# Last weight tiles of a perceiver layer in smaller pieces, and the last store on another queue

## What was changed

The last eight tiles are now split (`HALVED`): six of them in halves, the second last in quarters, the last in five pieces, of which the last two are the column halves of the last block. Loads, rounding and subtraction follow the pieces. The products of the last tile are written out piece by piece. The third store is issued by ScalarE instead of SyncE.

```diff
--- before.py
+++ after.py
@@ -67,6 +67,7 @@
 
 IDLE_PRODUCTS = 13
 RAW = 10
+HALVED = 8
 SPLIT = 5
 
 
@@ -116,12 +117,12 @@
 
 def pieces(t):
 
-    return BLOCKS if t >= TILES - 2 else 2 if t == TILES - 3 else 1
+    return BLOCKS + 1 if t == TILES - 1 else BLOCKS if t == TILES - 2 else 2 if t >= TILES - HALVED else 1
 
 
 def transfers(t):
 
-    return pieces(t) if t >= TILES - 3 else 1
+    return pieces(t) if t >= TILES - HALVED else 1
 
 
 def pieces_before(t):
@@ -237,8 +238,12 @@
             return slice(h * PAIRS, (h + 1) * PAIRS)
 
         def piece(t, n):
+            if t == TILES - 1:
+
+                last, half = BLOCKS - 1, COLS // 2
+                return (n, slice(0, COLS)) if n < last else (last, slice((n - last) * half, (n - last + 1) * half))
             size = BLOCKS // pieces(t)
-            return slice(n * size, (n + 1) * size)
+            return slice(n * size, (n + 1) * size), slice(0, COLS)
 
         def by_own(ap):
             return ap.rearrange("p i (b t) -> p b i t", b=OWN)
@@ -254,8 +259,8 @@
                     sp.wait_ge(ready, pieces_before(t - RAW + 1))
                 if transfers(t) > 1:
                     for n in range(pieces(t)):
-                        part = piece(t, n)
-                        sp.dma_start(raw[:, t % RAW, part], weights[t, :, part]).then_inc(piece_landed[t, n], 16)
+                        part, cols = piece(t, n)
+                        sp.dma_start(raw[:, t % RAW, part, cols], weights[t, :, part, cols]).then_inc(piece_landed[t, n], 16)
                 else:
                     sp.dma_start(raw[:, t % RAW], weights[t]).then_inc(landed[t % RAW], 16)
 
@@ -266,7 +271,7 @@
             sp.dma_start(bias_raw[0:2 * BIAS_ROWS], biases).then_inc(bias_landed, 16)
             for t in range(C_Q, TILES):
                 load(t)
-            for n, cols in enumerate(OUT_PARTS):
+            for n, cols in enumerate(OUT_PARTS[:-1]):
 
                 sp.wait_ge(res_done, n + 1)
                 sp.dma_start(out[:, cols], res[:, cols]).then_inc(stored, 16)
@@ -330,10 +335,10 @@
 
                     act.wait_ge(used, SPLIT_TILES[split_use(t) - SPLIT] + 1)
                 for n in range(pieces(t)):
-                    part = piece(t, n)
+                    part, cols = piece(t, n)
                     if transfers(t) > 1:
                         act.wait_ge(piece_landed[t, n], 16)
-                    nc.scalar.activation(w_hi[:, slot, part], raw[:, t % RAW, part], ACT.Copy).then_inc(hi_done, 1)
+                    nc.scalar.activation(w_hi[:, slot, part, cols], raw[:, t % RAW, part, cols], ACT.Copy).then_inc(hi_done, 1)
 
             def norm_hi(n, h):
 
@@ -478,6 +483,8 @@
 
                     act.wait_ge(used, TILES)
                 nc.scalar.activation(e16[:, cols], bank_s[:, cols], ACT.Copy).then_inc(e_done, 1)
+            act.wait_ge(res_done, len(OUT_PARTS))
+            nc.scalar.dma_start(out[:, OUT_PARTS[-1]], res[:, OUT_PARTS[-1]]).then_inc(stored, 16)
 
         @block.vector
         def _(dve):
@@ -502,10 +509,10 @@
 
             def lower_piece(t, n):
                 slot = split_use(t) % SPLIT
-                part = piece(t, n)
+                part, cols = piece(t, n)
                 dve.wait_ge(hi_done, pieces_before(t) + n + 1)
-                nc.vector.tensor_tensor(w_lo[:, slot, part], raw[:, t % RAW, part],
-                                        w_hi[:, slot, part].bitcast(F32), ALU.subtract).then_inc(ready, 1)
+                nc.vector.tensor_tensor(w_lo[:, slot, part, cols], raw[:, t % RAW, part, cols],
+                                        w_hi[:, slot, part, cols].bitcast(F32), ALU.subtract).then_inc(ready, 1)
 
             def lower_tile(t):
                 for n in range(pieces(t)):
@@ -970,7 +977,21 @@
 
                     use = T_HIDDEN + j // 2
                     pe.wait_ge(t_taken[use % 2], use // 2 + 1)
-                out_tile(DOWN + j, j, DOWN_TILES - 1, down, hidden.bitcast(F32) if DOWN + j in NATIVE else hidden, biased=True)
+                if j < DOWN_TILES - 1:
+                    out_tile(DOWN + j, j, DOWN_TILES - 1, down, hidden, biased=True)
+
+
+            per, slot = BLOCKS // HALVES, split_use(TILES - 1) % SPLIT
+            for n in range(pieces(TILES - 1)):
+                blk, cols = piece(TILES - 1, n)
+                h, b = divmod(blk, per)
+                pe.wait_ge(ready, pieces_before(TILES - 1) + n + 1)
+                for w in (w_hi, w_lo):
+                    done = nc.tensor.matmul(down[h][:, cols], hidden[:, (DOWN_TILES - 1) * per + b], w[:, slot, blk, cols],
+                                            start=False, stop=w is w_lo and n in (per - 1, BLOCKS))
+                if blk == per - 1:
+                    done.then_inc(first_half, 1)
+            done.then_inc(used, 1)
 
 
 def halves(w):
```

## The computation

```python
x = x + cross_attention(layernorm(x), ctx)      # 16 heads, causal, only Wq, Wkv_expand, Wout
x = x + self_attention(layernorm(x))            # Wq, Wk, Wv, Wo with biases
# ffn: H = 1024, N = 4096
X = layernorm(x).reshape(-1, H).astype(float16)
D = gelu(X @ W0.T + bias0).astype(float16)
E = (D @ W1.T + bias1).astype(float16)
x = x + E
```

## Where the time went without the edit

| what | value |
|---|---|
| time, median of 3 runs | 199.4 us (198.43 to 210.12) |
| time of the profiled execution | 197.32 us |
| its span, slowest core | 195.6 us |
| spans of the eight cores | 193.6 to 195.6 us |
| TensorE, VectorE, ScalarE busy | 173.8, 150.8, 130.0 us |
| weights' queue, share of 16 engines | 94.9% |
| moved, mean rate | 62.22 MB, 318 GB/s |

### Profiler output for the unedited kernel

The page is one execution under the profiler, slowest core; times in us unless marked ns, Lnnn a source line. Parts: engine busy times, 40 slices in busy tenths (PEclk is TensorE's granted clock), DMA queues, the critical chain, the costliest instruction groups (busy, mean ns, idle before and its releaser), DMA issues.

```text
span 195.6 us, 2485 instructions; the slowest of 8 cores (193.6 to 195.6 us)
## 1 busy us (share of the span) xinstructions
PE 173.8 (89%) x990; PEld 126.3 (65%) x990; DVE 150.8 (77%) x124; ACT 130.0 (66%) x120; POOL 7.9 (4%) x18
## 2 busy tenths in 40 slices
PE   0389999999999999999999999999999997566991
PEld 0334476655877887877778877776677765444640
DVE  1470457589589997798998789999899867686793
ACT  2222653499663779587388678989899774748391
POOL 3630000000010000000000010000000000000000
PEclk9999999999999999999999999999999999999999
DMA  6899999999999999999999999999999999999923
GB/s 184 258 325 328 337 367 323 357 325 347 354 345 333 347 355 333 345 343 332 320 318 322 343 350 328 343 337 352 342 345 335 338 355 337 357 309 276 274 96 107
DMA packets 10117, 62.22 MB, mean 318 GB/s; under 512 B 1129, under 2 KB 1513, under 8 KB 3067
## 3 DMA queue, kind: packets, MB, share of 16 engines
q1 hardware_dynamic: 10107, 62.08, 94.9%
HBM read 61.55 MB, written 0.52 MB: 317 GB/s over the span
## 4 chain that ended last, share of the span: by engine, by line
PE 34%; issue 30%; DMA 18%; DVE 11%; ACT 4%; SPq 0%; POOLq 0%; POOL 0%; DVEq 0%
PE accs L690 26%; DMA raw<-in_weights 18%; DVE w_lo L507 8%; PE bank_s L690 5%; ACT w_hi L336 3%; PE bank_t L792 1%; DVE stats L526 1%; DVE res L524 1%; PE accs L815 1%; PE accs L709 1%; DVE halfs L534 1%; PE bank_t L956 0%; PE bank_s L780 0%; PE bank_t L764 0%; ACT flat L358 0%
## 5 line engine op out<-in xcount | busy, mean ns | idle before, releaser
L507 DVE TENSOR_TENSOR w_lo<-raw,w_hi 128x2048 fp32r<-128x2048 f32 (+2 forms) x58 | 116.1, 2031 | 20.6 <-ACT w_hi L336 20.5
L336 ACT ACTIVATE w_hi<-raw 128x2048 fp32r<-128x2048 f32 (+2 forms) x58 | 98.8, 1710 | 24.4 <-DMA raw<-in_weights 17.6
L690 PE MATMUL accs<-w_hi,xT_hi 128*128 128x512 f32 x116 | 46.8, 403 | 0.6 <-DVE w_lo L507 0.6
L690 PE MATMUL accs<-w_lo,xT_hi 128*128 128x512 f32 x116 | 45.3, 391 | 0.0
L690 PE MATMUL bank_s<-w_hi,acts 128*128 128x512 f32 x64 | 26.7, 417 | 7.2 <-DVE w_lo L507 7.1
L690 PE MATMUL accs<-w_hi,acts 128*128 128x512 f32 x104 | 31.0, 397 | 0.0
L690 PEld LDWEIGHTS accs<-w_hi,xT_hi 128*128 128x128 f32 x116 | 21.8, 188 | 6.5 <-issue 1.7
L690 PE MATMUL bank_s<-w_lo,acts 128*128 128x512 f32 x64 | 25.0, 391 | 0.0
L690 PEld LDWEIGHTS accs<-w_lo,xT_hi 128*128 128x128 f32 x116 | 21.8, 188 | 4.2
L690 PEld LDWEIGHTS accs<-w_hi,acts 128*128 128x128 f32 x104 | 19.4, 188 | 4.5 <-issue 0.2
L690 PEld LDWEIGHTS bank_s<-w_hi,acts 128*128 128x128 f32 x64 | 12.0, 187 | 15.2 <-DVE w_lo L507 7.8
(11 more groups left out here) (73 smaller groups left out, 134.2 us busy)
## 6 DMA issues: line engine op xcount, KB each, us to landing
raw<-in_weights SPq DMA_DIRECT2D x55, 1024.0 KB, 18.3
raw<-in_weights SPq DMA_DIRECT2D x8, 256.0 KB, 22.1
raw<-in_weights SPq DMA_DIRECT2D x2, 512.0 KB, 25.9
res<-in_x SPq DMA_DIRECT2D x1, 512.0 KB, 3.5
out<-res SPq DMA_DIRECT2D x1, 256.0 KB, 2.4
out<-res SPq DMA_DIRECT2D x2, 128.0 KB, 2.3
ctx_T<-in_ctxT SPq DMA_DIRECT2D x1, 128.0 KB, 3.3
late<-in_biases SPq DMA_DIRECT2D x1, 72.0 KB
```

The costliest lines, as they stand in the source:

```text
L336: nc.scalar.activation(w_hi[:, slot, part], raw[:, t % RAW, part], ACT.Copy).then_inc(hi_done, 1)
L507: nc.vector.tensor_tensor(w_lo[:, slot, part], raw[:, t % RAW, part], w_hi[:, slot, part].bitcast(F32), ALU.subtract).then_inc(ready, 1)
L690: last = nc.tensor.matmul(bank, tokens, w, start=start and n == 0, stop=stop and n == len(passes) - 1)
```

## Expected

The prediction took the stream of weights to bound the kernel's end. From 199.4 us it took 0.4 (column halves) and 0.2 (last store) and added 0.3 (added transfers), giving 199.1 us, range 197.6 to 200.8.

## On the chip

Change in run time: +0.51%.

The changed kernel takes 198.67 us (median of 22 runs, 197.82 to 211.48), the kernel before 197.69 us (22 runs): ratio 1.0051, 95% interval 1.0027 to 1.0076. It is about 1.0 us slower (0.5 to 1.5). In some executions of any of these kernels the cores of one die, or of both, run at a lower granted clock and take longer; ratios and their intervals here leave those executions out, medians do not.

The account below looks back on a forecast made before the run.

Parts of the forecast that it names:

- the price of the added transfers: Weight stream: six added transfers could cost 0.29 us each, 1.7 us in all, but only 0.3 us was charged.
- the way to the other side: Every added transfer costs its full 0.29 us, last landing 2 us later, kernel 200.8 us; no chance of its own given.
- it brings nothing to the end: Halving five more tiles only starts their work sooner, before 184.93 us, where everybody waits for data: no gain.
- The column halves: Last block: last subtraction falls about 0.22 us, last products about 0.3, ScalarE adds about 0.15; net 0.4 us saved.
- The last store: End of kernel: issuing the third store from its own queue saves the last store about 0.2 us.
- The rival that the prediction named: Added transfers cost 0.29 us each, column halves more; last landing 2 us later, 200.8 us; no chance of its own given.
- no buffer comes free earlier: Last loads: halving frees no buffer that a later load wants, since they wait for tiles ahead of the halved ones.

## Looking back

### Why the prediction was wrong

**The outcome.** The change made the kernel 1.0 us slower (ratio 1.0051, interval 1.0027 to 1.0076), where 0.3 us less was forecast. The main cause is that five more tiles, the eighth to the fourth last, are loaded in two transfers of 512 KB instead of one of 1 MB. Taking that back alone, with all the rest of the change in place, gave 1.0000 (0.9973 to 1.0028); adding it alone to the kernel before gave 1.0149 (1.0121 to 1.0178), which is 3.0 us. The forecast time, 199.1 us, is near the measured 198.67 by luck: it started from 199.4 us, the median of three runs, and 22 runs of the same kernel gave 197.69.

**The failed step: the price of the added transfers.** The prediction had the term in hand (six added transfers at 0.29 us, 1.7 us in all) but charged 0.3, since in the kernel before the rate falls at 173.75 us, before most small pieces. It kept the whole sum as the way to the other side. The reason for the 0.3 does not hold: on the core read, the fourth last tile, the last whole one, has its first increment in at 174.03 us and its last at 177.99, so the small transfers behind it begin just where the rate falls. In the changed kernel the last whole tile is the ninth last, its first increment is in at 158.7 to 160.0 us on the eight cores, and a fall begins there. Measured, the five halved tiles alone cost 3.0 us, or 0.6 us for each added transfer, twice even the full price. The trace shows what goes with it. With them the rate from 160 to 165 us drops from 331 to 362 GB/s to 265 to 341, and the fourth last tile has fully landed at 180.95 us instead of 178.2. The Trainium skill ("DMA: Bandwidth & Descriptors", section Bandwidth) has the rule "Batch DMAs to ≥1 MiB for ≥75% of peak"; these runs agree with its direction, for transfers queued one behind another.

| kernel | fourth last tile landed | later by | second bank copy starts | from there to the end of the span | ratio of time to before | in us |
|---|---|---|---|---|---|---|
| before | 178.2 us | | 191.4 | 3.6 | | |
| whole loads, rest of the change | 178.15 | 0.0 | 190.1 | 3.9 | 1.0000 | 0.0 |
| the same, rows of 4 KB | 178.6 | 0.4 | 191.0 | 4.3 | 1.0020 | 0.4 |
| the whole change | 179.9 | 1.7 | 191.7 | 4.2 | 1.0051 | 1.0 |
| halves alone | 180.95 | 2.75 | 193.7 | 4.3 | 1.0149 | 3.0 |
| quarters alone | 182.25 | 4.05 | 195.2 | 3.7 | 1.0205 | 4.1 |

The second bank copy is ScalarE's, of the first part of the second output half. The times before the ratio are medians of the eight cores of one profile each. "Quarters alone" loads the same five tiles in four transfers each.

**The second failed step: "it brings nothing to the end".** The prediction held that the finer steps of rounding and subtraction lie before 184.93 us, where everybody waits for data. That was read from one core, and there it holds. Its chain of waits does end its last transfer with the fourth last tile, at 152.12 + 25.87 = 177.99 us, but the products behind it were not all without waits:

```profile
182.39 3.91 PE bank_s L690 x16
186.31 0.12 issue
186.43 5.15 PE bank_s L690 x16
```

Sixteen products take 3.91 us when TensorE runs on. The last sixteen took 5.15, two for each quarter of 0.65 us on VectorE, so there the quarters set the pace. On four of the other cores (0, 1, 4 and 5) the fourth last tile did: 1.92 us rounding, 2.30 us subtraction, then 32 products without a stop for 7.74 us, 12.1 us from the landing to the second bank copy whatever the quarters do. The remaining four had 1.1 to 2.3 us to spare by this sum. So a late landing of that tile passes to the end, at once on four cores and on all when it is late by more than that: with the halves alone 2.75 us of delay went with 3.0 us of time, with quarters 4.05 with 4.1. How closely they agree is in part chance, as on some cores a lower clock added to the time (last section), and the part after the bank copy differs too (table).

In the changed kernel the tile is worked on in halves (rounding 1.07 us, subtraction 1.24 us before the products can go on), and the products of the last four tiles took 9.4 to 11.6 us on every core, so nowhere did they run on from that tile without a stop. The finer steps thus take most of the weight off it: its landing was 1.7 us later, and the second bank copy only 0.3. The rest of the loss lies after that copy in this profile (4.2 us to the end of the span against 3.6). That part is as long in other kernels too, with whole loads and rows of 4 KB 4.3, and short with quarters, so it does not follow the loads; with one profile of each kernel it stays open how the 1.0 us divides. With the loads whole, the fine steps, the column halves and the store from ScalarE together gave a ratio of 1.0000, so at most 0.5 us is gained by all three, where 0.6 was forecast for the last two. In that profile the median core copied its bank 1.25 us earlier than before, but the slowest one 0.9 us later than the slowest before (192.53 against 191.60); its TensorE had waited 1.31 and 1.06 us for late pieces and had a granted clock of 0.74 from 185 to 190 us.

**The column halves.** 0.4 us was forecast. The time between the two bank copies on ScalarE fell from 1.27 to 1.11 us on the slowest cores; where the products ran without a stop (cores 0, 1, 4 and 5 before) it was 1.10 to 1.13 already. So the gain there is 0.16 us (0.21 on the core where it is largest): where TensorE itself is the limit, cutting the last subtraction saves nothing, and the products have as many columns as before. The forecast took the last subtraction for the limit. That does occur: in the kernel with the store alone changed, two cores whose chain ran from landings at 187.5 and 189.1 us had 1.64 and 1.65 us between the copies. The column halves were not run by themselves.

**The last store.** 0.2 us was forecast; alone it gave a ratio of 1.0003 (0.9971 to 1.0035), too wide to show or exclude so little. On core 3 the store is issued 0.03 us after its add instead of 0.09 (192.85 to 192.88, against 192.78 to 192.87), and its issue takes 0.37 us instead of 0.45, which makes 0.14 us. The Trainium skill says this of issuing on several engines ("DMA: Bandwidth & Descriptors", section Issuing engines are not separate DMA queues): it saves only the sequencer's time. The trace agrees: what is saved is in these 0.14 us.

**What stayed right.** The rival that the prediction named holds, against its own forecast of the direction: added transfers cost and move the landing. By the code no buffer comes free earlier, as it said. Rows of half the length are not the cause so far as one run tells: whole transfers with rows of 4 KB kept 336 to 342 GB/s from 160 to 165 us and cost 0.4 us, with an interval (0.9992 to 1.0049) that reaches both zero and nearly the whole loss.

**What stays open.** Why the first five added transfers cost 2.75 us of landing and ten more only 1.3 us is not explained. That the rate falls where the transfers turn small speaks for a loss that comes once at the turn, but no run moved the turn without changing the number. SyncE's issue of the pieces stretches too (duration in ns: least, median, most, then first and last start), from this in the kernel before

```profile
L260 SPq DMA_DIRECT2D raw<-in_weights x55: 327/328/1252, 1.7 to 152.1; - x55
```

for whole tiles to this in the changed kernel:

```profile
L263 SPq DMA_DIRECT2D raw<-in_weights x21: 328/1463/5005, 142.7 to 178.3; - x21
```

It still begins 9.4 us or more ahead of each landing, so the queue did not run dry. Nor is a slow issue enough for the dip: with whole transfers of 4 KB rows issues took up to 4.9 us on the core looked at (5.7 on another), and from 160 to 165 us all cores kept 336 GB/s or more. Also open is why 2.35 to 3.16 us pass from the end of the last store's issue to the end of the span in the changed kernel, and 1.86 to 2.40 before. The queue does not explain it: with the store back on SyncE it was 2.45 to 2.68, and with the store on ScalarE as the only change 1.90 to 2.50. How much of the loss goes through a lower clock was not separated either: the median over cores and executions was 0.998 before, 0.991 with the whole change, 0.989 with halves alone and 0.983 with quarters.

### What to carry to other kernels

In a stream of loads that fills the queue, splitting a transfer to let the engines start earlier has a price at the stream itself: here five more transfers delayed a tile's landing by 2.75 us, and the kernel with finer steps of rounding and subtraction lost 1.0 us where the one without lost 3.0. Split the work without splitting the load, or split loads only where the last landing is followed by idle engines. Before crediting a wait at the end to one transfer, read the chain of waits on every core: here the landing of an earlier tile held four of eight. And compare each row of the chain with what the same work takes without waits: sixteen products that took 5.15 us and not 3.91 were held by something that the chain does not name.

### What the runs showed of the hardware

- A transfer's sixteen increments come far apart in a full queue: 3.9 us from the first to the last for the whole fourth last tile before, 5.3 us for its second half with halves alone, 6.2 us for its last quarter with quarters (medians of eight cores). A tile is usable when the last one is in, so the landing moved by more than the bytes did: the first 60 MB were in at 181.1 us before and 182.1 with the halves alone, 1.0 us later, beside 2.75 us for the tile.
- The rate falls where whole transfers of 1 MB give way to smaller ones, and recovers in part behind that. With halves alone the stretch from 160 to 165 us moves 281 GB/s (median of the cores) and the next one 343, with quarters 245 and 334, in the kernel before 347 and 352.
- Transfers to 64 partitions move at 220 to 239 GB/s, those to 128 partitions at about 345. The Trainium skill ("SBUF — State Buffer", section Door 1) has 64 partitions reach 8 of the 16 ports, with about 218 GB/s as the limit; the measured rates lie up to a tenth above that.
- Waiting longer can lower TensorE's clock. With the halves alone, core 7 (columns as in the windows above):

```profile
165.00:170.00 5.00, 2.47 (x10) 1.43 (x8) 3.04 (x2) 2.52 (x2) 0.00 (x0) 1.00 1.01 326
170.00:175.00 5.00, 4.30 (x11) 3.10 (x12) 2.85 (x2) 2.39 (x2) 0.00 (x0) 0.66 0.97 342
```

TensorE was busy 2.47 of 5 us, and in the next 5 us the mean granted clock was 0.66, between its levels of 2.4 and 1.2 GHz. The eleven products then took 4.30 us of busy time. It did not reach the end on this core, where the last 32 products took 7.74 us, as before. On core 6 of the same kernel it did, after TensorE had waited 2.01 us up to 184.82:

```profile
185.00:190.00 5.00, 5.00 (x16) 3.93 (x16) 4.94 (x7) 3.70 (x7) 0.00 (x0) 0.66 0.55 204
```

There the last 32 products took 9.1 us, and so they did on three of the eight cores with quarters alone. A late landing can thus cost more than its own delay.
